# A vision tower in one launch: the second attention's norm, softmax and gate reordered, its values in two banks, and pixel products moved

### What is the reference?

```python
q, k, v = (shape_heads(xn @ W + b) for W, b in ((Wq, bq), (Wk, bk), (Wv, bv)))       # 12 heads of 16
scores = q @ k^T + einsum("bhid,ijhd", q, pos_k) + einsum("ijhd,bhjd", pos_q, k)
attn = softmax(scores / sqrt(3 * 16))
h = h + (attn @ v) @ Wo + bo
gate = argmax(layernorm(h) @ gate_w + gate_b - gate_center)   # one of 4 experts for each token
```

### Which lines change?

- Second attention, VectorE: `norm_apply(4, c)` comes right behind the bias addition; the maximum and the subtraction follow it. The subtraction, the exponential and the row sums are done in two halves, one for each side.
- Both attentions: the values of each side go to a bank of their own, with a semaphore each; ScalarE copies each side by itself, and the projection waits for each side.
- Second attention, TensorE: the norm of `c` is transposed ahead of the values, and its gate product comes ahead of the projection; ScalarE copies the transposed norm ahead of the values.
- Start of the second attention: the first scores come ahead of the first value projection, the second value projection ahead of the second scores, and fewer clock-keeping products (2 in place of 4) follow. At its end these products go to other places and banks.
- The stores of the rows come ahead of the load of the next norm in the DMA queue of SyncE.
- First stage: four of the six pixel products of side 0, in place of two, come ahead of `ffn_turn`.

```diff
@@ -274,8 +274,8 @@
         norm_at = {0: 16, 1: 64, 2: 64, 4: 64}
         norm_out = {0: xn_a, 1: xn_b, 2: xn_b, 4: xn_b}
         norm_outT = {0: xnT_a, 1: xnT_b, 2: xnT_c, 4: xnT_b}
-        norm_bank = {0: 2, 1: 7, 2: 6, 4: 6}
-        V0, V1 = 2, 2
+        norm_bank = {0: 2, 1: 7, 2: 6, 4: 3}
+        V0, V1, O0, O_LAST, O1 = 2, 2, (3, 7), (3, 5), (0, 6)
...
@@ -436,14 +436,14 @@
                 load_v(i, 1)
             with sp.Fori(3, NP - 1) as i:
                 load_terms(i)
+                store_rows(i - 3)
                 load_norm(i + 1)
                 store_v(i, 1)
-                store_rows(i - 3)
                 load_experts(i - 3)
                 load_v(i, 1)
             load_terms(NP - 1)
+            store_rows(NP - 4)
             store_v(NP - 1, 1)
-            store_rows(NP - 4)
...
@@ -561,24 +561,24 @@
                     if n % 4 == 3:
                         last.then_inc(sem["pt_ps"], 1)
 
-            def values(at, n):
-
-                for u in range(2):
+            def values(at, banks):
+
+                for u, n in enumerate(banks):
                     pe.wait_ge(sem["pT_ready"], 3 * at + 2 + u)
                     for b in range(GI):
                         for c in range(2):
                             for r in range(3):
                                 p = 3 * c + r
-                                i0 = (2 * u + c) * TT + b * NTOK
+                                i0 = c * TT + b * NTOK
                                 last = nc.tensor.matmul(bk(n)[32 * r:32 * r + 32, i0:i0 + NTOK],
                                                         vblk[0:SLOT, (b * 2 + u) * 6 + p, :],
                                                         pTa[:, 6 * u + p, b * NTOK:(b + 1) * NTOK],
                                                         start=True, stop=True)
-                last.then_inc(sem["o_ps"], 1)
+                    last.then_inc(sem["o_ps"], 1)
 
             def project_out(at, weights, n):
-                pe.wait_ge(sem["oT_ready"], at + 1)
                 for u in range(2):
+                    pe.wait_ge(sem["oT_ready"], 2 * at + u + 1)
                     last = project_tokens(bk(n)[0:TT, u * C:(u + 1) * C], oT[:, u], weights)
                 last.then_inc(sem["y_ps"], 1)
 
@@ -696,10 +696,10 @@
                         pe.wait_ge(sem["l1_k_stored"], c)
                     if n is not None:
                         pe.wait_ge(sem["f_biased"], 2 * c + 1)
-                        embed(n, 0, 0, 2)
+                        embed(n, 0, 0, 4)
                     ffn_turn(c)
                     if n is not None:
-                        embed(n, 0, 2)
+                        embed(n, 0, 4)
                 elif n is not None:
                     if a is not None:
                         pe.wait_ge(sem["rms2_in"], a + 1)
...
@@ -867,56 +867,66 @@
                 high_terms(4 * ((g + 1) % 2), qT_high, pk_pairs, g)
             pe.wait_ge(sem["rel_dve"], 18)
 
+            def gate_product(c):
+
+                pe.wait_ge(xnT_s[4], c + 1)
+                for u in range(2):
+                    last = project_tokens(bk(1)[0:TT, u * NE:(u + 1) * NE], xnT_b[:, u], slab("gate"))
+                last.then_inc(sem["gate_ps"], 1)
+
             def step1(a, b, c, n=None, idle=0):
 
                 if a is not None:
                     if b is not None:
                         pe.wait_ge(sem["biased2"], a)
                     scores(NP + a)
-                    keep_clock(1, idle)
+                    keep_clock(3, idle)
                 if b is not None:
-                    if c is not None:
-                        pe.wait_ge(xnT_s[4], c)
                     if a is None:
                         pe.wait_ge(sem["biased2"], NP)
                     elif c is not None:
                         pe.wait_ge(sem["choice_step"], c)
                     turn(NP + b, TURN1 if a is not None else TURN1_LAST)
-                    if a is None:
-                        keep_clock(2, 1)
                 if n is not None:
                     pe.wait_ge(sem["load_xnT"], n * 16 + 16)
                     pe.wait_ge(sem["v_copied"], NP + n)
                     front_v(slab("v1"), V1, (0,))
-                elif a is not None:
-                    keep_clock(3, 1)
+                elif b is not None:
+                    pe.wait_ge(sem["v_copied"], 2 * NP)
+                    keep_clock(V1, 1)
+                if c is not None:
+                    pe.wait_ge(xnT_s[4], c)
+                    if a is not None:
+                        transpose_norm(4, c)
                 if b is not None:
                     pe.wait_ge(sem["vblk_ready"], NP + b + 1)
                     pe.wait_ge(sem["pT_ready"], 3 * (NP + b) + 3)
-                    values(NP + b, 0)
+                    values(NP + b, O1)
                 if n is not None:
                     front_v(slab("v1"), V1, (1,))
-                if c is not None and b is not None:
-                    transpose_norm(4, c)
                 if c is not None:
+                    if a is not None:
+                        gate_product(c)
+                    else:
+                        if b is None:
+                            keep_clock(V1, 3)
+                        transpose_norm(4, c)
                     pe.wait_ge(sem["h3"], c + 1)
-                    pe.wait_ge(sem["choice_step"], c)
                 if b is not None:
                     project_out(NP + b, slab("o1"), 7)
-                if c is not None:
+                if c is not None and a is None:
                     if b is None:
-                        keep_clock(2, 3)
-                        transpose_norm(4, c)
-                        keep_clock(2, 1)
-                    pe.wait_ge(xnT_s[4], c + 1)
-                    for u in range(2):
-                        last = project_tokens(bk(1)[0:TT, u * NE:(u + 1) * NE], xnT_b[:, u], slab("gate"))
-                    last.then_inc(sem["gate_ps"], 1)
-
+                        keep_clock(V1, 1)
+                    pe.wait_ge(sem["choice_step"], c)
+                    gate_product(c)
+
+            step1(0, None, None)
             pe.wait_ge(sem["load_xnT"], 16)
             front_v(slab("v1"), V1)
-            step1(0, None, None, 1)
-            step1(1, 0, None, 2, 4)
+            pe.wait_ge(sem["load_xnT"], 32)
+            pe.wait_ge(sem["v_copied"], NP + 1)
+            front_v(slab("v1"), V1)
+            step1(1, 0, None, 2, 2)
             step1(2, 1, 0, 3)
             with pe.Fori(1, NP - 3) as i:
                 step1(i + 2, i + 1, i, i + 3)
@@ -1348,7 +1358,31 @@
                                 rel_t[:, :, 0:288].rearrange("p u (s x) -> p s u x", s=2), ALU.add)
                 V.tensor_tensor(by_side[:, :, 2], scored[:, :, 2], rel_t[:, :, 288:432], ALU.add)\
                     .then_inc(sem["biased2"], 1)
-                centre(NP + i, sem["biased2"], i + 1)
+
+            halves = [slice(s * H * NTOK, (s + 1) * H * NTOK) for s in range(2)]
+
+            def centre1(i):
+                dve.wait_ge(sem["biased2"], i + 1)
+                V.tensor_reduce(row_max, all_scores, AX, ALU.max).then_inc(sem["row_max1"], 1)
+                dve.wait_ge(sem["row_max1"], i + 1)
+                for s in range(2):
+                    part = sc_a[:, halves[s]].rearrange("p (g j) -> p g j", j=NTOK)
+                    V.tensor_tensor(part, part, row_max[:, s * H:(s + 1) * H].unsqueeze(2).broadcast_to([TT, H, NTOK]),
+                                    ALU.subtract).then_inc(sem["centred1"], 1)
+
+            def probabilities1(i):
+                for s in range(2):
+                    dve.wait_ge(sem["exped1"], 2 * i + 1 + s)
+                    V.tensor_reduce(row_sum[:, s * H:(s + 1) * H],
+                                    pr_a[:, halves[s]].rearrange("p (g j) -> p g j", j=NTOK), AX, ALU.add)\
+                        .then_inc(sem["row_sum1"], 1)
+                dve.wait_ge(sem["row_sum1"], 3 * i + 2)
+                V.reciprocal(row_sum, row_sum).then_inc(sem["row_sum1"], 1)
+                dve.wait_ge(sem["row_sum1"], 3 * i + 3)
+                V.tensor_tensor(pp[:].rearrange("p (g x) -> p g x", x=64)[:, :, 0:NTOK],
+                                pr_a[:].rearrange("p (g j) -> p g j", j=NTOK),
+                                row_sum.unsqueeze(2).broadcast_to([TT, 2 * H, NTOK]), ALU.mult)\
+                    .then_inc(sem["pn_ready"], 1)
...
@@ -1402,7 +1436,8 @@
                         plain(dve)
                     norm_apply(4, c)
                 if a is not None:
-                    probabilities(NP + a)
+                    centre1(a)
+                    probabilities1(a)
                 if b is not None:
                     add_residual(b, sem["y_ps"], NP + b, 7, sem["h3"], 4)
                 if c is not None:
...
+            def exponentials1(i):
+                for s in range(2):
+                    part = slice(s * H * NTOK, (s + 1) * H * NTOK)
```

(31 more changed lines are left out.)

### What did one profiled run look like?

The page is one execution under the profiler, slowest core; times in us unless marked ns, Lnnn a source line. Parts: engine busy times, 40 slices in busy tenths (PEclk is TensorE's granted clock), DMA queues, the critical chain, the costliest instruction groups (busy, mean ns, idle before and its releaser), DMA issues.

```text
span 652.1 us, 19076 instructions
## 1 busy us (share of the span) xinstructions
PE 585.2 (90%) x7088; PEld 517.5 (79%) x7089; DVE 412.3 (63%) x883; ACT 256.5 (39%) x690; POOL 266.5 (41%) x461
## 2 busy tenths in 40 slices
PE   7879899999999999999999886898998759999994
PEld 6768788888888888887777775687887539999993
DVE  4457677777778787776753592868888372443431
ACT  2244554555545455642533301545556202112210
POOL 3122553727346372643552001424422126766762
PEclk9889999999999999998899977979999869999998
DMA  7401202011110111000000064347766101112110
GB/s 253 179 21 42 64 12 63 16 56 41 41 61 10 61 33 49 21 11 21 12 1 22 4 211 142 99 142 205 213 183 177 42 9 45 50 54 60 55 42 12
DMA packets 27352, 46.23 MB, mean 71 GB/s; under 512 B 4070, under 2 KB 21278, under 8 KB 27182
## 3 DMA queue, kind: packets, MB, share of 16 engines
q1 hardware_dynamic: 23854, 36.70, 18.9%
q0 software_dynamic: 3024, 5.32, 2.8%
q10 hardware_dynamic: 432, 3.63, 1.5%
HBM read 31.22 MB, written 15.29 MB: 71 GB/s over the span
## 4 chain that ended last, share of the span: by engine, by line
PE 38%; DVE 19%; issue 17%; POOL 13%; DVEq 3%; ACT 1%; DMA 1%; POOLq 1%; SPq 0%; ACTq 0%
PE ps L549 8%; PE ps L964 6%; PE ps L460 4%; PE ps L978 4%; DVE col L1057 3%; DVEq L1513 2%; PE ps L506 2%; PE ps L528 2%; DVE xn_b L1033 2%; PE ps L827 2%; DVE big L1332 2%; DVE col L1065 2%; POOL col L1863 2%; PE ps L662 2%; DVE sc_a L1130 1%
## 5 line engine op out<-in xcount | busy, mean ns | idle before, releaser
L1852 POOL TENSOR_SCALAR col<-col 108x2 f32<-108x2 f32 x44 | 10.9, 248 | 147.0 <-DVE col L1026 144.8
L964 PE MATMUL ps<-kT_all,big 96*128 96x128 f32 x504 | 60.5, 276 | 1.7 <-DVE big L1496 1.7
L964 PEld LDWEIGHTS ps<-kT_all,big 96*128 96x128 f32 x504 | 57.9, 190 | 3.7 <-DVE big L1496 3.7
L1832 ACT ACTIVATE big<-ps 128x384 f32<-128x384 f32 x42 | 20.6, 491 | 99.7 <-PE ps L964 99.7
L549 PE MATMUL ps<-kblk,qz 64*108 64x144 f32 x792 | 58.5, 302 | 1.3 <-POOL kblk L2005 1.3
L549 PEld LDWEIGHTS ps<-kblk,qz 64*108 64x108 f32 x792 | 53.4, 182 | 4.1 <-issue 2.6
L506 PE MATMUL ps<-tokc,xg 128*108 128x192 f32 x264 | 48.1, 327 | 1.0 <-DVE xg L1086 1.0
L978 PE MATMUL ps<-big 128*128 x252 | 44.3, 326 | 0.0
L506 PEld LDWEIGHTS ps<-tokc,xg 128*108 128x108 f32 x264 | 42.4, 173 | 1.5 <-DMA tokc<-tok_in 1.1
L460 PE MATMUL ps<-wc,xnT_a 97*108 97x192 f32 (+1 forms) x176 | 37.1, 346 | 6.3 <-DMA xnT_a<-rel_scratch 6.3
L1579 ACT ACTIVATE pTa<-ps 100x432 f32<-100x432 f32 x66 | 30.2, 531 | 31.5 <-PE ps L559 31.5
(11 more groups left out here) (228 smaller groups left out, 1397.5 us busy)
## 6 DMA issues: line engine op xcount, KB each, us to landing
x_sb<-x_in SPq DMA_DIRECT2D x22, 324.0 KB, 3.1
big<-moe_in SPq DMA_DIRECT2D x8, 672.0 KB, 6.2
wc<-w_in ACTq DMA_DIRECT2D x1, 2833.5 KB, 9.7
rel_scratch<-big SPq DMA_DIRECT2D x6, 445.5 KB
xg<-rel_scratch SPq DMA_DIRECT2D x11, 243.0 KB
rel_scratch<-big SPq DMA_DIRECT2D x11, 162.0 KB
big<-rel_scratch SPq DMA_DIRECT2D x11, 162.0 KB
rel_scratch<-xnT_c SPq DMA_DIRECT2D x11, 162.0 KB, 2.0
```

The lines of the kernel that those rows point to most:

```text
L964: last = nc.tensor.matmul(bank(u, m // 3)[:, m % 3 * TM:(m % 3 + 1) * TM], w1_now[0:HC + c, u, c, m * 128:(m + 1) * 128], mxT[0:HC + c, u, ...
L1832: A.activation(hidT[:, u, half * 3 * TM:(half + 1) * 3 * TM], bank(u, half)[:, 0:3 * TM], ACT.Gelu).then_inc(sem["hid_ready"], 1)
```

### What were the times without the change?

| stretch (us) | length | TensorE busy | VectorE busy | ScalarE busy | GpSimd busy | granted clock |
|---|---|---|---|---|---|---|
| whole span | 652.1 | 585.2 | 412.3 | 256.5 | 266.5 | 0.954 |
| first stage, 100 to 300 | 200 | 195.36 | 152.89 | 105.00 | 98.67 | 1.00 |
| second attention, 395 to 516 | 121 | 107.94 | 90.40 | 59.15 | 35.64 | 0.94 |
| of it, 450 to 500 | 50 | 45.87 | 42.86 | 28.66 | 17.82 | 1.00 |
| its end and the choice, 500 to 520 | 20 | 15.43 | 10.37 | 7.66 | 1.84 | 0.91 |

### What happened to the run time?

The kernel now needs 0.68% more time.

The changed kernel takes 659.36 us (median of 20 runs, 654.09 to 670.4), the kernel before 655.77 us beside it (650.04 to 662.5). The ratio is 1.0068, with a 95% interval of 1.0043 to 1.0093: it is slower by about 0.7%, some 4.5 us by the ratio. The profiled execution of the changed kernel took 667.38 us and was one of the slow ones (granted clock 0.931), so its total says less than its single steps; the long norm, the wait for it and the steps at half the clock return in the profile of an ordinary execution, that of the kernel with the softmax in one piece.

What follows compares the result with a forecast made beforehand. TensorE nearly full (45.87 of 50 us), VectorE close behind (42.86), leaving waits to win: period 4.5, start 3, end 2, first stage 2.5 us; sum 12, counted as 11, so 656.45 - 11 = 645.5 us, range 637 to 654.

Steps and rivals of the forecast that it cites:

- The norm right behind the bias: Second attention, VectorE: norm rows come about 2 us after the scores, so TensorE's 0.68 us wait for them goes.
- A period of about 9.0 us: Second attention: pairs follow every 9.0 us in place of 9.49, 0.5 us in some nine pairs, 4.5 us.
- The other side, as it was put: Early norm and halves make VectorE longer, 0.3 us in nine pairs; later turn costs 0.3 in nine steps: 662 us.
- Start, end and first stage: Second attention starts some 3 us sooner, ends about 2 us sooner; first stage gains 0.3 us in nine steps, near 2.5.

### Why was the prediction wrong?

The forecast was 645.5 us; the kernel took 659.36 us against 655.77 us before, slower by 0.7%.

The main cause is the place of the second attention's norm. Behind the bias addition it runs while GpSimd spreads the next pair's keys (`spread_k1`, two multiplications with a mask that take 2.5 us together), and there it takes 2.45 us in place of 0.66. TensorE, whose transpose of the norm now stands ahead of the values and of all that follows, waits 1.80 us for it. A pair takes 10.48 us at full clock in place of 9.49, and 13.75 us where the clock falls. With the norm back behind the subtraction, and the transpose and the gate product back with it, the kernel took 639.58 us (ratio 0.9736 against 1.0068): the difference of the ratios is 0.0332, some 22 us of 655. The order on TensorE is not needed for most of that: with everything left as changed and only the keys held back until the norm is done, the kernel took 644.77 us (ratio 0.9821). The norm alone moved in the old kernel made it slower too (667.52 us, ratio 1.0124).

- **The norm right behind the bias, its rows there about 2 us after the scores, so that TensorE's wait goes.** This is the step that failed. It carried the norm's 0.66 us to a place where another engine was at work; the rows were there 3.5 us after the bias began (4.3 before), and the wait, now ahead of the values, grew from 0.68 to 1.80 us. Without the collision the step holds: with the keys held back until the subtraction was done, the rows were there 1.7 us after the bias began, and TensorE did not wait for them. The trace of before already had the sign: the subtraction took 1.51 us in one pair and 2.38 us in another where GpSimd worked beside it, and 1.06 us where GpSimd was idle. What had covered the keys was the maximum, which is not lengthened beside them (1.05 us):

```profile
412.31 1.06 DVE L1059 TENSOR_TENSOR sc_a<-sc_a,col 108x864 f32<-108x864 f32 x1
...
420.96 2.38 DVE L1059 TENSOR_TENSOR sc_a<-sc_a,col 108x864 f32<-108x864 f32 x1
...
451.43 1.63 POOL L2002 TENSOR_TENSOR kblk<-kT_all,head_mask 128x864 f32<-128x864 f32 x1
...
452.24 1.05 DVE L1057 TENSOR_REDUCE col<-sc_a 108x24 f32<-108x864 f32 x1
...
453.02 0.91 POOL L2005 TENSOR_TENSOR kblk<-kT_all,head_mask 128x432 f32<-128x432 f32 x1
453.33 1.51 DVE L1059 TENSOR_TENSOR sc_a<-sc_a,col 108x864 f32<-108x864 f32 x1
```

- **A period of about 9.0 us, worth 4.5 us.** It became a loss of 12.2 us over seven pairs in the profiled run. About 6.5 of these are clock: two steps fell to half speed for a part and took 13.75 us. With the keys held back, whichever way, the granted clock from 450 to 500 us is 1.00. No steady period came to 9.0 us; the shortest, with the norm back in its old place, is 9.31.
- **The ways to keep the norm early.** Keys held back until the subtraction was done made the scores wait 1.44 us for them (10.19 us a pair, 647.97 us); keys right behind the norm lengthened the subtraction from 1.13 to 2.63 us (9.97 us a pair, 644.77 us). Both beat the kernel before, neither beats the norm in its old place (9.31 us a pair, 639.58 us). The prediction saw VectorE's load only as its own instructions; the 2.5 us of key spreading block it too, unless they fall on the bias and the maximum.
- **The other side, as it was put.** The prediction named VectorE as the longer engine by its added instructions, 0.3 us a pair, which gave 662 us. That lies near the measured time, but for another reason: the added half instructions are not what cost, as with the softmax in one piece the changed kernel was no faster (663.22 us).
- **Start, end and first stage gained, and more than forecast.** The first bias came 4.1 us sooner after the position terms (3 forecast), the end was 2.1 us shorter (2 forecast), a pair of the first stage 0.5 us shorter (0.3 forecast). With the norm back in its old place, 14.3 of the 14.9 us between the profiled executions lie there, where the forecast had 7.5, and a part of them is the clock of the first stage. So those 639.58 us lie below the forecast, though the period brought next to nothing of its 4.5 us. Which of the smaller changes (banks, order of the stores, pixel products, clock-keeping products) brought how much was not measured one by one.

### What carries over to other kernels?

Before an instruction of VectorE is moved, look at what GpSimd does at its new place: operations that run beside it untouched (here a reduction, and an addition with one operand in PSUM) are cover, and a change that moves them out of that place uncovers the rest. A wait that the move was to remove can then grow, as here from 0.68 to 1.80 us, and some steps with the longer wait ran in part at half the clock. When several small moves come together, put the one back whose instruction got longer, before judging the others.

### What did the runs show of the hardware?

- Beside GpSimd's `tensor_tensor` on SBUF, a `tensor_scalar` with SBUF input (108x192) took up to 2.46 us in place of 0.37, and a `tensor_tensor` with two SBUF inputs (108x864) up to 2.38 us in one piece, 2.63 in two, in place of 1.06 and 1.13. A `tensor_reduce` (1.05 us) and a `tensor_tensor` with one operand in PSUM (0.45 us) kept their times.
- The norm waited out two GpSimd instructions in a row: it was issued at 457.15, the second of them began at 458.29, and yet the norm ended only behind it, at 459.31. It works the other way as well: GpSimd's instruction of 0.91 us took 1.72 us when VectorE's product had begun 0.11 us ahead of it.
- With waits of 1.80 us for the norm TensorE ran some steps in part at half its clock (13.75 us a pair; a granted clock of 0.86 from 450 to 500 us with the softmax in one piece). The kernel before, with waits of 0.68 us, kept 1.00 there, and so did the two kernels with the keys held back, where TensorE waited 1.44 us a pair for the keys or 1.25 us for VectorE. No run changed the length of a wait alone, so that the wait brings the fall is not shown.
